# Attention output and rotary sums: where eight small matmuls and one addition are issued

### Which function is being tuned?

```python
q = q * cos + _rotate_half(q) * sin
k = k * cos + _rotate_half(k) * sin
qg = q.reshape(B, N_KV_HEADS, g, T, hd)
scores = jnp.einsum('bgnqd,bgkd->bgnqk', qg, k) * scale
scores = jnp.where(causal, scores, jnp.asarray(-1e+30, scores.dtype))
attn = jax.nn.softmax(scores, axis=-1)
out = jnp.einsum('bgnqk,bgkd->bgnqd', attn, v)
...
gate = _mx_linear(x2d, gate_w)
up = _mx_linear(x2d, up_w)
h = jax.nn.silu(gate) * up
out = _mx_linear(h, down_w)      # _mx_linear(x, w) = _mx_dequant(x) @ _mx_dequant(w).T
```

### Which lines change?

The attention output of a unit was twelve matmuls of 33 columns behind the up product: for each of four heads high by high, high by low, low by high, summed in PSUM. Now the value's high and low parts lie side by side in SBUF. For each head one matmul of 66 columns multiplies the high probabilities by both parts, and one of 33 columns adds the low probabilities by the high part into the first half. The four pairs are issued one each before the four groups of three matmuls of the up product, so their waits stand ahead of the up product. VectorE adds the two halves with a reduction over two (264 elements in, 132 out a partition, from and to PSUM) before the reciprocal and the scaling read the sum. Apart from this, the sum of the rotated queries and keys (128x640) is made by GpSimd, directly behind its two products, where it was made by VectorE one step later; only for the tiles of units 12 and 16 it stays on VectorE.

```diff
--- before.py
+++ after.py
@@ -60,7 +60,7 @@
     NB = C // BLOCK
     J = IT // KT
     STEPS = B * NK
-    assert T == P and IT == 2 * GROUP and NK == 4 and CK == P and C == 512 and STEPS % GROUP == 0
+    assert T == P and IT == 2 * GROUP and NK == 4 and NR == KT and CK == P and C == 512 and STEPS % GROUP == 0
     KD = HD + 1
     TILES = IT
     WO_AT = TILES
@@ -126,8 +126,8 @@
         qc = carve(NQK * HD).rearrange("p (h d) -> p h d", d=HD)
         qs = carve(NQK * HD).rearrange("p (h d) -> p h d", d=HD)
         parts = [carve16(NQK * 4 * HD).rearrange("p (h w d) -> p h w d", w=4, d=HD) for _ in range(2)]
-        vpart = [[carve16(136)[:, 0:NK * KD].rearrange("p (g d) -> p g d", d=KD) for _ in range(2)]
-                 for _ in range(2)]
+        vboth = [carve16(NK * 68).rearrange("p (g d) -> p g d", d=68) for _ in range(2)]
+        vpart = [(both[:, :, 0:KD], both[:, :, KD:2 * KD]) for both in vboth]
         qkt = [carve16((NR + 1) * P).rearrange("p (h t) -> p h t", t=P) for _ in range(2)]
         sm = [carve(NR * P).rearrange("p (h t) -> p h t", t=P) for _ in range(2)]
         nmax = [carve(NR) for _ in range(2)]
@@ -200,7 +200,8 @@
         t_banks = (bk_gate, bk_up, bk_pt)
         hmax_ps = bk_up[:, 0:NB]
         xmax_ps = bk_row[:, 0:NB]
-        o_ps = bk_qo[:, 352:352 + NR * 36].rearrange("p (h d) -> p h d", d=36)
+        o_ps = bk_qo[:, 0:NR * 68].rearrange("p (h d) -> p h d", d=68)
+        osum = bk_qo[:, 288:288 + NR * 34].rearrange("p (h d) -> p h d", d=34)[:, :, 0:KD]
 
 
         consts_in = sem("consts_in")
@@ -263,6 +264,7 @@
         ph_ready = sem("ph_ready")
         pl_ready = sem("pl_ready")
         o_ready = sem("o_ready")
+        osum_ready = sem("osum_ready")
         rsum_ready = sem("rsum_ready")
         ao_ready = sem("ao_ready")
         aot_in = sem("aot_in")
@@ -337,6 +339,9 @@
 
         def ffn_live(b, c):
             return not isinstance(b, int) or 0 <= b + c < STEPS
+
+        def vector_adds(b, n):
+            return isinstance(b, int) and b + n in (12, 16)
 
         def unit_live(b, c):
             return not isinstance(b, int) or 0 <= b + c + LEAD < STEPS
@@ -622,30 +627,33 @@
                                      gate_t[:, 1, k, cols], k == 0, k == KT - 1)
                     last.then_inc(g_ready, 1)
                     ge(pe, hst, 2 * b + 2 * c)
-                    if final(b, c):
-                        for half in range(2):
-                            cols = slice(j * 512 + half * HALF, j * 512 + (half + 1) * HALF)
-                            for k in range(KT):
-                                last = three(last_up[half][:, 0:HALF], rows[:, k, :], rows[:, KT + k, :],
-                                             up_t[:, 0, k, cols], up_t[:, 1, k, cols], k == 0, k == KT - 1)
-                            last.then_inc(u_ready, 1)
-                    else:
-                        for k in range(KT):
-                            last = three(bk_up[:], rows[:, k, :], rows[:, KT + k, :], up_t[:, 0, k, cols],
-                                         up_t[:, 1, k, cols], k == 0, k == KT - 1)
-                        last.then_inc(u_ready, 1)
-
                 if unit(4):
                     if (kc - 4) % 4 == 0:
                         ge(pe, v_ready, b + kc - 4 + 4)
                     ge(pe, pt_in[(kc - 4) % 2], turned(b, kc - 4))
                     ge(pe, ao_ready, b + kc - 4)
-                    u, tile = (kc - 4) % 4, pt[(kc - 4) % 2]
-                    vh, vl = vpart[((kc - 4) // 4) % 2]
-                    for n in range(NR):
-                        last = three(o_ps[:, n, 0:KD], tile[:, n, :], tile[:, NR + n, :],
-                                     vh[:, u, :], vl[:, u, :], True, True)
-                    last.then_inc(o_ready, 1)
+                for k in range(KT):
+                    if unit(4):
+                        u, tile = (kc - 4) % 4, pt[(kc - 4) % 2]
+                        both = vboth[((kc - 4) // 4) % 2]
+                        pe.matmul(o_ps[:, k, 0:2 * KD], tile[:, k, :], both[:, u, 0:2 * KD],
+                                  start=k == 0, stop=False, skip_group_check=True)
+                        last = pe.matmul(o_ps[:, k, 0:KD], tile[:, NR + k, :], both[:, u, 0:KD],
+                                         start=False, stop=k == NR - 1, skip_group_check=True)
+                        if k == NR - 1:
+                            last.then_inc(o_ready, 1)
+                    if ffn_live(b, c) and not final(b, c):
+                        last = three(bk_up[:], rows[:, k, :], rows[:, KT + k, :], up_t[:, 0, k, cols],
+                                     up_t[:, 1, k, cols], k == 0, k == KT - 1)
+                        if k == KT - 1:
+                            last.then_inc(u_ready, 1)
+                if final(b, c):
+                    for half in range(2):
+                        cols = slice(j * 512 + half * HALF, j * 512 + (half + 1) * HALF)
+                        for k in range(KT):
+                            last = three(last_up[half][:, 0:HALF], rows[:, k, :], rows[:, KT + k, :],
+                                         up_t[:, 0, k, cols], up_t[:, 1, k, cols], k == 0, k == KT - 1)
+                        last.then_inc(u_ready, 1)
 
                 if unit(1):
                     ge(pe, qkt_in[(kc - 1) % 2], 16 * b + 32 * ((kc - 1) // 2 + 1))
@@ -949,6 +957,11 @@
                     ge(pool, qlo_ready, b + kc + 4)
                     nc.gpsimd.tensor_tensor(qc, xn, rope_c[:], ALU.mult).then_inc(qc_ready, 4)
 
+                if tile_live(-4) and not vector_adds(b, kc + 4):
+                    ge(pool, qc_ready, b + kc + 4 + 4)
+                    ge(pool, qs_ready, b + kc + 4 + 4)
+                    nc.gpsimd.tensor_tensor(qc, qc, qs, ALU.add).then_inc(qr_ready, 4)
+
                 if tile_live(-2):
                     part = parts[((kc + 2) // 4) % 2]
                     ge(pool, qhi_ready, b + kc + 2 + 4)
@@ -1129,17 +1142,19 @@
                     v.tensor_reduce(hmax_ps, blocks(hh32), AX, ALU.max, apply_absolute_value=True).then_inc(hst, 1)
 
                 if unit(4):
+                    u = (kc - 4) % 4
                     ge(v, o_ready, b + kc - 3)
                     ge(v, ao_ready, b + kc - 4)
-                    v.reciprocal(rsum.unsqueeze(2), o_ps[:, :, HD:KD]).then_inc(rsum_ready, 1)
-
-                if unit(4):
-                    u = (kc - 4) % 4
-                    ge(v, rsum_ready, b + kc - 3)
+                    v.tensor_reduce(osum, o_ps[:, :, 0:2 * KD].rearrange("p h (w d) -> p h d w", w=2), AX, ALU.add
+                                    ).then_inc(osum_ready, 1)
+                    ge(v, osum_ready, b + kc - 3)
+                    v.reciprocal(rsum.unsqueeze(2), osum[:, :, HD:KD]).then_inc(rsum_ready, 1)
                     if u == 0:
                         ge(v, aol_ready, b + kc - 4 - 4)
+                        v.sem_inc(v_waited, 1)
+                    ge(v, rsum_ready, b + kc - 3)
                     v.tensor_tensor(ao[((kc - 4) // 4) % 2][:, u * P:(u + 1) * P].rearrange("p (h d) -> p h d", d=HD),
-                                    o_ps[:, :, 0:HD], rsum.unsqueeze(2).broadcast_to([P, NR, HD]), ALU.mult
+                                    osum[:, :, 0:HD], rsum.unsqueeze(2).broadcast_to([P, NR, HD]), ALU.mult
                                     ).then_inc(ao_ready, 1)
 
                 if ffn_live(b, c) and not final(b, c):
@@ -1179,7 +1194,7 @@
                     ge(v, xst, b + kc - 11 + 4)
                     v.reciprocal(xsc[:, NB:2 * NB], xsc[:, 0:NB]).then_inc(xsc_ready, 4)
 
-                if tile_live(-3):
+                if tile_live(-3) and vector_adds(b, kc + 3):
                     ge(v, qc_ready, b + kc + 3 + 4)
                     ge(v, qs_ready, b + kc + 3 + 4)
                     v.tensor_tensor(qc, qc, qs, ALU.add).then_inc(qr_ready, 4)
```

### Where does the old version spend its time?

One profiled execution on the slowest core, in us unless ns is written; L12 is line 12 of the kernel. 1 busy time (PEld: TensorE's weight loads), 2 busy tenths in 40 slices (PEclk: granted clock), 3 DMA queues, 4 the chain that ended last, 5 costly groups with the idle time before them and its releaser, 6 DMA issues.

```text
span 1350.4 us, 26081 instructions
## 1 busy us (share of the span) xinstructions
PE 1226.0 (91%) x7308; PEld 603.9 (45%) x7308; DVE 1110.1 (82%) x2209; ACT 757.6 (56%) x1587; POOL 1040.0 (77%) x969
## 2 busy tenths in 40 slices
PE   0455549999999999999999999999999999999998
PEld 0233324444444444444444444444444444444443
DVE  7999777888888888888888888888888888876554
ACT  1567774656556655655565556556556655553322
POOL 3778896888888888888888888888888878865553
PEclk9975768999999999999999999999999999999999
DMA  9845743666655665566556666666656666664222
GB/s 315 310 111 131 155 109 81 124 139 131 133 129 125 127 135 128 130 133 134 126 123 129 131 127 128 137 138 130 132 127 128 128 130 131 126 125 94 63 63 55
DMA packets 467318, 177.40 MB, mean 131 GB/s; under 512 B 431936, under 2 KB 436416, under 8 KB 466240
## 3 DMA queue, kind: packets, MB, share of 16 engines
q1 hardware_dynamic: 467264, 176.77, 58.7%
HBM read 55.05 MB, written 16.78 MB: 53 GB/s over the span
## 4 chain that ended last, share of the span: by engine, by line
PE 72%; DVE 10%; POOL 7%; issue 5%; ACT 3%; DMA 2%; DVEq 0%; POOLq 0%; ACTq 0%; SPq 0%
PE bk_acc L688 7%; PE bk_gate L688 7%; PE bk_gate L690 7%; PE bk_acc L690 7%; PE bk_acc L689 7%; PE bk_gate L689 7%; PE bk_up L688 7%; PE bk_up L689 7%; PE bk_up L690 7%; DVE area L1241 2%; DMA area<-area 2%; PE bk_row L688 2%; PE bk_row L689 2%; PE bk_row L690 2%; PE bk_s L655 2%
## 5 line engine op out<-in xcount | busy, mean ns | idle before, releaser
L757 ACT ACTIVATE bk_ht<-area 128x512 f32<-128x512 f32 x127 | 76.4, 602 | 287.8 <-POOL area L934 287.8
L916 POOL TENSOR_TENSOR area<-area 128x512 f16<-128x512 f32 x127 | 147.2, 1159 | 99.4 <-ACT area L793 99.4
L911 POOL TENSOR_TENSOR area<-area 128x512 f32<-128x512 f32 x127 | 134.7, 1060 | 107.1 <-DVE area L1083 106.9
L688 PE MATMUL bk_acc<-down_t,area 128*128 128x512 f16 x512 | 194.1, 379 | 2.5 <-DMA area<-area 2.4
L688 PE MATMUL bk_gate<-gate_t,area 128*128 128x512 f16 x512 | 194.8, 381 | 0.8 <-DVE area L1101 0.7
L689 PE MATMUL bk_gate<-gate_t,area 128*128 128x512 f16 x512 | 194.8, 380 | 0.0
L690 PE MATMUL bk_gate<-gate_t,area 128*128 128x512 f16 x512 | 194.6, 380 | 0.0
L689 PE MATMUL bk_acc<-down_t,area 128*128 128x512 f16 x512 | 194.0, 379 | 0.0
L690 PE MATMUL bk_acc<-down_t,area 128*128 128x512 f16 x512 | 194.0, 379 | 0.0
L688 PE MATMUL bk_up<-up_t,area 128*128 128x512 f16 x512 | 193.6, 378 | 0.0
L689 PE MATMUL bk_up<-up_t,area 128*128 128x512 f16 x512 | 193.6, 378 | 0.0
(11 more groups left out here) (208 smaller groups left out, 2772.7 us busy)
## 6 DMA issues: line engine op xcount, KB each, us to landing
area<-in_x_dram SPq DMA_DIRECT2D x64, 256.0 KB, 3.0
area<-area SPq DMA_TRANSPOSE x577, 3.1
x_scratch<-area SPq DMA_DIRECT2D x32, 256.0 KB, 2.2
area<-x_scratch SPq DMA_DIRECT2D x32, 256.0 KB, 2.9
out_dram<-area SPq DMA_DIRECT2D x32, 256.0 KB, 2.2
gate_t<-in_L_ffn_gate_w_dram SPq DMA_DIRECT2D x4, 1024.0 KB, 9.6
up_t<-in_L_ffn_up_w_dram SPq DMA_DIRECT2D x1, 4096.0 KB, 19.2
down_t<-in_L_ffn_down_w_dram SPq DMA_DIRECT2D x1, 4096.0 KB, 21.1
```

What stands on the lines that cost most here:

```text
L688: pe.matmul(dst, lhs_hi, rhs_hi, start=start, stop=False)
L911: nc.gpsimd.tensor_tensor(blocks(hd), blocks(yq[(c - 1) % 2]), spread(hm[(c - 1) % 2], NB), ALU.mult).then_inc(hd_ready, 1)
L916: nc.gpsimd.tensor_tensor(hdp[:, 1, :], hd, hdp[:, 0, :], ALU.subtract).then_inc(hlo_ready, 1)
```

### How long did it take before?

| what | value |
|---|---|
| median of 3 runs | 1350.54 us (1350.1 to 1351.79) |
| profiled execution, own time | 1352.22 us |
| profiled execution, span | 1350.4 us |
| busy in the span: PE, DVE, ACT, POOL | 1226.0, 1110.1, 757.6, 1040.0 us |
| busy from 600 to 900 us: PE, DVE, ACT, POOL | 300.00, 258.79, 179.16, 244.83 us |
| busy from 140 to 300 us: PE, DVE, ACT, POOL | 127.86, 128.26, 102.38, 130.31 us |
| granted TensorE clock, 140 to 300 and 600 to 900 us | 0.83 and 1.00 |

### Did it help?

New time over old: 1.0212, so slower.

The changed kernel takes 1379.47 us (1378.33 to 1381.6) against 1350.59 us (1350.1 to 1351.79): ratio 1.0212, 95% interval 1.0199 to 1.0225. It is 28.9 us slower; the prediction was 1341.5 us.

The account below looks back on a forecast made before the run. TensorE was taken as the bound from 300 us: 10 to 11 us saved on the path, less 1 us for GpSimd delays and 1 us for 140 to 300 us, gave 1341.5 us, range 1336 to 1354.

Parts of the forecast that it names:

- VectorE's new reduction: VectorE's sum of the halves: estimated 0.4 us for 264 elements, with a wait some 0.5 us a unit, 2.0 us a tile.
- Neither passes TensorE, so most of it is hidden: VectorE's reduction and GpSimd's rotary sum, about 1.55 us a tile, leave both engines below TensorE, so little shows.
- 1 us for all that shows: Allowance for a few tenths of waiting a tile when GpSimd's 1.55 us delay in one step of four shows.
- partly caught up by the next idle time: GpSimd's 1.55 us delay in one step of four is partly recovered, leaving a few tenths of waiting a tile.
- The slack: Behind GpSimd, 1.26 us from a rounded product's transposes ending at 710.99 to the down product at 712.25.
- TensorE's saving, 10 to 11 us: Attention output's four pairs take 0.22 us for 0.31, saving 0.09 to 0.10 us a unit, in 116 of 128 units.
- a penalty for their place between wide matmuls: On TensorE, no price was expected for the pairs' place there, since the weights change anyway.
- 1 us for the stretch from 140 to 300 us: Allowance for the early part of the kernel, where TensorE isn't full.
- The opposite case that I named: GpSimd and VectorE delays aren't caught up; TensorE waits 0.7 us or more in 29 tiles, 20 us; 1360 us; slower 0.21.

### Why was the prediction wrong?

**The main cause.** Each step's block-wise rounding is handed from GpSimd to ScalarE and VectorE and back to GpSimd for the next step: a closed loop. The rotary sum on GpSimd stands inside it, between the cosine product and the rounding behind it, and makes the loop longer than TensorE's work. Moving the sum back to VectorE in the changed kernel gave 1355.8 us for 1379.5; moving it alone in the kernel before gave 1370.8 us for 1350.2. With it the pace is 36.62 us a tile (one pass through the four steps of a sequence) whether TensorE does twelve small matmuls or eight, against 35.74 before. In the chain of waits that ended last TensorE's share fell from 72% to 16%. Of the 28.9 us the moved sum has 20.6 by itself and VectorE's new reductions about 5.6; some 3 us come with the weaving only when the sum is on GpSimd, all by the tenth tile, and why stays open.

**"Neither passes TensorE, so most of it is hidden": this step failed.** It judged GpSimd by its busy share (82%, to become 86%) and allowed 1 us for all that shows. An operation is hidden by idle time that stands behind it and ahead of whoever needs the engine next, and GpSimd's is not there: it had 2.1 us idle a tile ahead of one step's rounding, and none between the rotary products and the next step's. An addition of the same size that nobody reads cost nothing in the idle place (1350.7 us) and 26.0 us behind the products (1376.2 us). The delay was not "partly caught up by the next idle time", as I wrote: GpSimd's longest idle time is a wait for VectorE, which the delayed rounding holds up in turn, and with the sum moved alone it is still 2.03 us, for 2.10.

**How much the loop had to spare.** The moved sum put 1.68 us a tile between the cosine product and the rounding behind it, and the pace rose by only 0.88. The rest was not slack. From the start of the cosine product to the end of the fourth GpSimd operation behind the rotary products (L934 of the kernel before) a tile takes 7.26 us before, 8.24 with the sum moved alone and 8.44 with the unread addition behind the products (means, 380 to 1090 us). The delays there are 0.98 and 1.18 us, and the pace rose by 0.88 and 1.09: about 0.1 us a tile to spare, an estimate from these numbers. The trace of the kernel before says the same: VectorE's reading of the last gate product ends 0.14 us ahead of the first gate product of a tile at 706.54 us, and 1.01 us ahead ten tiles later, 0.09 us more each tile. The other 0.7 us came back since VectorE's addition no longer runs beside these four: before, it stretched the third to 1.82 us in one tile and the fourth to 1.63 in the next, and with the sum moved they take 1.16 and 1.05.

**The slack was misread, and read from one consumer only.** I compared the end of a transpose's row with the start of the down product (1.26 us). That row (L536, 709.75 us) is the transpose of the probabilities, and the duration in such a row is that of the issue (transposes land 3.1 us after it in the median). The rounded product's own transpose is issued by L528:

```profile
708.30 1.26 SPq L528 DMA_TRANSPOSE area<-area  x1
```

It lands at 711.63 us by its semaphore, 0.56 us ahead of the weight load at 712.19 that waits for it: the slack was less than half of what I took, and far less than the sum's 1.55 us. Nor is it the wait that counts. TensorE in the changed kernel waits mostly elsewhere: for VectorE's reading of the scores (0.38 us idle at 718.88) and of the gate product (0.44 us at 722.30), 0.65 and 0.59 us a tile by the start times.

**TensorE's saving, 10 to 11 us: right as a mechanism, mis-sized, and then not paid out.** The pairs (one matmul of 66 columns and one of 33, for three of 33) run at 0.06 us each without a penalty for their place between wide matmuls, 0.24 us for 0.31: 0.07 us a unit, 8 us in 116 units, where I had 0.09 to 0.10. With the weaving alone (no reduction, sum on VectorE) the kernel took 1348.6 us, 1.6 us less than before, at the edge of what the interval can tell from nothing. Of 0.28 us a tile saved, 0.09 came out (35.74 to 35.65 us); 0.21 turned into waiting ahead of the gate product, until VectorE had read the last one. That fits the 0.1 us above: the same loop stood that close behind TensorE, so a saving on TensorE could give no more, and a delay in the loop cost nearly all of itself. The Trainium skill, "TensorE: Matmul & The Clock Gate", section "Step-by-step: what each phase is for", says that the weight loads are pulled ahead of matmuls in flight. This case's traces agree: the weights of a pair's first matmul are loaded from 707.09 us, beside a 512-column matmul that started at 707.08, for a start at 707.30.

**VectorE's new reduction: right in size (431 ns), not free.** It cost 7.2 us with the sum on VectorE (1355.8 against 1348.6 us), 3.9 of them by 329 us, where I allowed 1 us for the stretch from 140 to 300 us, and about 5.6 us in the changed kernel (1379.5 against 1373.9). There it is 0.21 us a tile, though two reductions of 0.46 us stand in the chain of waits: other operations of VectorE got shorter beside it. I had expected 0.93 us for them after seeing the result, and was wrong in that too.

**The range and the other side.** The opposite case that I named, delays not caught up and 1360 us, was the right kind, with a chance of 0.21 for slower; its size of 0.7 us a tile was short of the 1.09 us measured.

The Trainium skill, "Perfetto Trace Analysis", section "Optimizing Scalar/DVE Operations", warns that moving work between VectorE and GpSimd might not help, since they share a read port. The traces show such an effect (last section), but the addition in the idle place overlaps VectorE as well and costs nothing, and the move gave back 0.7 us a tile by it: here the position in the loop decides, not the port.

### What carries over to other kernels?

Before an operation moves to another engine, find the idle time directly behind its new place, and follow what the next operation on that engine releases until the chain comes back; a busy share and the slack to one consumer say neither. When one engine is busy for all of a stretch, measure how far behind the second loop is before a saving on the first is counted: here it was about 0.1 us in 35.7. A dummy operation whose result nobody reads, put in two places, tells position from load in one run each.

### What did the runs show of the hardware that I had not expected?

VectorE's 128x640 addition takes 0.83 us where GpSimd waits at its start (736.73 us, with the extra addition behind the products) and 1.77 us where a GpSimd operation has begun just before it; GpSimd's next one then takes 1.63 us in place of 1.05. Timelines of the kernel before, VectorE and then GpSimd:

```profile
725.09 1.77 DVE L1185 TENSOR_TENSOR area<-area 128x640 f32<-128x640 f32 x1
```

```profile
725.02 1.16 POOL L920 TENSOR_TENSOR area<-area 128x512 f16<-128x512 f32 x1
726.13 1.63 POOL L934 TENSOR_TENSOR area<-area 128x512 f32<-128x512 f32 x1
```

The added time of VectorE is about what was left of L920 when it started (725.09 to 726.18), and L934 ends with the 0.6 us on top that L1185 ran on beside it: they take turns rather than share. The Trainium skill, "SBUF — State Buffer", section "SBUF: two separate sides", says that the shared port pair is an exclusive lock held for a whole instruction, by GpSimd or by a VectorE operation with two SBUF inputs. These rows agree, as far as two overlaps show it.
